# A decoder of four batches: first mixture in plain F32, buffers and banks of its own, second mixtures last

### What does this kernel compute?

```python
x = _layernorm(x + _L0_attn_ref(x, ...))    # 16 heads, each token looks at its 7 neighbours
x = _layernorm(x + _L0_xattn_ref(x, ...))   # tanh(feature + text) for 77 text keys, softmax, gate
x = _layernorm(x + _L0_ffn_ref(x, ...))     # first mixture: top 2 of 8 experts, below
x = _layernorm(x + _L1_attn_ref(x, ...))    # scores of 512 keys, the 32 largest kept
x = _layernorm(x + _L1_xattn_ref(ctx_1024, ctx_1024, x, ...))   # softmax over 77 keys
x = _layernorm(x + _L1_ffn_ref(x, ...))     # second mixture: 8 experts and a shared one, gelu

def step(acc, inputs):                       # first mixture, one expert
    gup, dn, ce = inputs
    g, u = jnp.split(x @ gup.T, 2, axis=-1)
    acc = acc + ce[:, None] * (jax.nn.silu(g) * u @ dn.T)
    return (acc, None)
```

### Which lines change?

The first mixture multiplies one plain F32 copy of a transposed tile with plain F32 weights, one product where there were three; the low halves, their subtractions and the eight splits of these weights go. What this frees in SBUF gives tiles, gathered rows, gated and hidden rows, the tanh attention's softmax and the rank scratch tiles of their own. Banks are dealt out anew: transposed tiles and transposed hidden rows share bank 5, and bank 6 serves attentions. Down products stand one step earlier. Which engine does the sums of the tanh attention changes, and the list is a new one, in which all second mixtures come at the end. One load more (gup_sb) at the start takes the place of eight staged ones.

The diff, cut to its core; the first part shows the sums, the part of the old list that held the first second mixtures, and the end of the new one:

```diff
-SUMS = (" vvvvvvvv      v   vvvv v      v    vv  ",
-        "               v   vvvv vvvv   g  g     ",
-        "  v        g         g    v      g      ",
-        "       g v  g g              g   g      ")
+SUMS = (" vvv vvgv      vvv   vvvvv v v       v  ",
+        "                                        ",
+        "vggg g                                  ",
+        "               g g g             vg     ")
...
-halves.0 t router.0 route.0 gpr route_exp.0 weigh.0 tprrtgprgp rho_rows.2 t rho_turn.2 g rho_shift.2 tgt rho_exp.2
-gate_sums.2.0 gttg gate_sums.2.1 gt gate_sums.2.2 tggtgttt pow.2 gate_apply.2 norm_a.2.2 ggtgguu turn_x2.2 u
-logits_x2.2 rank.2.0 rank.2.1 u gather.1.0 positions.2 place.2.0 share_exp.2 u place.2.1 project.3 u product.3.0
-product.3.1 gather.1.1 gather.1.2 gather.1.3 combine.1.0 product.3.2 product.3.3 value.3 scatter.2.0 combine.1.1
-scatter.2.1 score.3 rows.3 scatter.2.2 u to_tokens.3 u norm_b.1.1 shift.3.0 shift.3.1 exp.3 uu probability.3 u
-to_rows.3 u rest.3 spread.3.0 u spread.3.1 blend.3.0 spread.3.2 blend.3.1 spread.3.3 blend.3.2 blend.3.3 uu share.2
-output.3 keys.1 u scatter.2.3 norm_a.3.1 key_sums.1 turn.3 u turn_b.1.1 load_ctx.2 feature.3 fp.3 uurru kq.1 v1.1 r
...
+turn_b.2.1 tgt share.3 gtgtgtg kq.2 t v1.2 gtg kscore.2.0 kscore.2.1 keys.2 uu top.2.0.0 top.2.0.1 gather.3.0
+kscore.2.2 gather.3.1 kscore.2.3 top.2.0.2 uu gather.3.2 uuu top.2.0.3 u kept.2.0 context.2.0 top.2.2.0 uu gather.3.3
+u top.2.2.1 top.2.2.2 top.2.2.3 kept.2.2 uu key_sums.2 context.2.2 combine.3.0 u kout.2 uu norm_b.2.2 turn_b.2.2 uu
+xscore.2 weigh.1 halves.1 xshift.2 uu load_ctx.3 xexp.2 u residual.2.2 xturn.2 uu xout.2 xsum.2 xadd.2 uu norm_b.0.4
+uu norm_b.2.3 combine.3.1 u norm_b.3.1 turn_b.3.1 store.0 turn_b.2.3 u kq.3 v1.3 kscore.3.0 router.2 kscore.3.1 u
+route.2 route_exp.2 top.3.0.0 uu top.3.0.1 keys.3 uuu top.3.0.2 u top.3.0.3 uu halves.2 uuu residual.2.3 u weigh.2
+kscore.3.2 kscore.3.3 uuu top.3.2.0 u kept.3.0 top.3.2.1 top.3.2.2 top.3.2.3 context.3.0 kept.3.2 uuu key_sums.3
+context.3.2 u norm_b.1.4 kout.3 norm_b.3.2 uu turn_b.3.2 u xscore.3 xshift.3 residual.3.2 xexp.3 u xturn.3 u xout.3 uu
+xsum.3 xadd.3 u norm_b.3.3 u turn_b.3.3 halves.3 router.3 route.3 route_exp.3 uuu weigh.3 residual.3.3 norm_b.2.4
+store.1 store.2 uuuuuuuuuuuuuuuuuu norm_b.3.4 store.3
...
-X_GROUPS = ((0, 1), (1, 4), (4, 8), (8, 10), (10, 12), (12, NT))
-X_RING = 8
+X_GROUPS = ((0, 1), (1, 4), (4, 8), (8, NT))
...
-WEIGHT_PARTS = E + ((E + 1) * I1 + 1023) // 1024
+WEIGHT_PARTS = ((E + 1) * I1 + 1023) // 1024
...
-        gup_hi = sb("gup_hi", E * 2 * I0, F32R)
-        gup_lo = sb("gup_lo", E * 2 * I0, F32R)
+        gup_sb = sb("gup_sb", E * 2 * I0)
...
-        feat = sb("feat", S)
+        feats = [sb(f"feat{k}", S) for k in range(2)]
...
-        x_hi = sb("x_hi", 2 * 128, F32R)
-        x_lo = sb("x_lo", 2 * 128, F32R)
+        x2T_sb = sb("x2T_sb", S)
+        x_tiles = sb("x_tiles", NT * 128)
+        x_cols = sb("x_cols", 2 * 128)
+        gated_sb = sb("gated_sb", 2 * S)
+        hid_sb = sb("hid_sb", 2 * S)
+        picked_sb = sb("picked_sb", 2 * T * 128)
+        rho_e_sb = sb("rho_e_sb", T * KP)
+        rho_m_sb = sb("rho_m_sb", T * KP)
+        r0_scratch = sb("r0_scratch", 2 * T * E * E)
...
+        near_bank = [(P[0], P[1], P[2]), (P[4], P[5], P[3]), (P[0], P[1], P[6]), (P[0], P[1], P[6])]
+        mix_bank = [(P[0], P[1]) if b < 2 else (P[6], P[6]) for b in range(B)]
+        cross_bank = [P[6] if b == 0 else P[2] for b in range(B)]
...
+        gated = [span(gated_sb, k * S, S) for k in range(2)]
+        hid_T = [span(hid_sb, k * S, S) for k in range(2)]
+        hid6 = [span(a_big, k * C1 * S, C1 * S) for k in range(2)]
...
+            eng.dma_start(gup_sb[:, :], gup).then_inc(tail_weights_in, 16)
             eng.dma_start(down_sb[:, :], down).then_inc(tail_weights_in, 16)
...
             def half(b, n):
...
-                    if done + i >= 1:
-                        eng.wait_ge(xT_lo_ready, done + i)
-                    eng.transpose(tile(P[5], i % 2), tile_rows[b][i], ident).then_inc(xT_psum, 1)
+                    if done + max(i - 2, 0) >= 1:
+                        eng.wait_ge(hT_ready, done + max(i - 2, 0))
+                    if i >= 1:
+                        eng.wait_ge(xT_ready, done + i)
+                    eng.transpose(P[5][:, 0:128], tile_rows[i], ident).then_inc(xT_psum, 1)
 
                 def mix_up(i, h):
                     if h == 0:
-                        eng.wait_ge(xT_lo_ready, done + i + 1)
+                        eng.wait_ge(xT_ready, done + i + 1)
                     if i >= 1:
                         eng.wait_ge(gated_ready, 2 * (done + i - 1) + h + 1)
-                    part = slice(h * E * I0, (h + 1) * E * I0)
-                    hi = gup_hi[:, part][:, bass.ds(at_of[i], I0)]
-                    lo = gup_lo[:, part][:, bass.ds(at_of[i], I0)]
-                    mm(P[3 + h][:, :], xT_hi[i % 2], hi, start=True, stop=False)
-                    mm(P[3 + h][:, :], xT_hi[i % 2], lo, start=False, stop=False)
-                    mm(P[3 + h][:, :], xT_lo[i % 2], hi, start=False, stop=True).then_inc(gu_psum, 1)
+                    part = gup_sb[:, h * E * I0:(h + 1) * E * I0]
+                    mm(P[3 + h][:, :], x_col[i % 2], part[:, bass.ds(at_of[i], I0)], start=True, stop=True)\
+                        .then_inc(gu_psum, 1)
 
                 def turn_h(i):
                     eng.wait_ge(gated_ready, 2 * (done + i + 1))
-                    if done + i >= 1:
-                        eng.wait_ge(hT_ready, done + i)
+                    eng.wait_ge(xT_ready, done + min(i + 3, NT))
                     for c in range(C0):
-                        last = eng.transpose(tile(P[6], c), tile(gated[b][i % 2], c), ident)
+                        last = eng.transpose(tile(P[5], c), tile(gated[i % 2], c), ident)
                     last.then_inc(hT_psum, 1)
 
                 def mix_down(i):
...
                         eng.wait_ge(y_ready, done + i)
                     for c in range(C0):
                         w = down_sb[:, c * 128:][:, bass.ds(at_of[i], 128)]
-                        last = mm(tile(P[7], i % 4), tile(hid_T[b][i % 2], c), w, start=(c == 0), stop=(c == C0 - 1))
+                        last = mm(tile(P[7], i % 4), tile(hid_T[i % 2], c), w, start=(c == 0), stop=(c == C0 - 1))
                     last.then_inc(y_psum, 1)
 
                 if n == -1:
                     eng.wait_ge(offsets_ready, b + 1)
                     if b == 0:
-                        eng.wait_ge(tail_weights_in, 32)
-                        eng.wait_ge(split_done, WEIGHT_PARTS)
+                        eng.wait_ge(tail_weights_in, 48)
                         eng.wait_ge(fp_ready, 2)
-                    if b >= 2:
-                        eng.wait_ge(part6_ready, PARTS)
                     expert(0)
                     turn_x(0)
                     return
                 if h == 0 and i + 1 < NT:
                     expert(i + 1)
                     turn_x(i + 1)
+                if h == 1 and 1 <= i <= NT:
+                    turn_h(i - 1)
                 if i < NT:
                     mix_up(i, h)
-                if h == 1 and 1 <= i <= NT:
-                    turn_h(i - 1)
-                if h == 0 and 3 <= i <= NT + 2:
-                    mix_down(i - 3)
+                if h == 0 and 2 <= i <= NT + 1:
+                    mix_down(i - 2)
...
             def up(b, n):
...
-                        eng.wait_ge(y_ready, NT * (B if b >= 1 else 2))
+                        if b == 0:
+                            eng.wait_ge(y_ready, NT * B)
+                            eng.wait_ge(split_done, WEIGHT_PARTS)
+                            eng.wait_ge(r_step, 1)
...
             def gate_tile(b, n):
...
-                    act(xT_hi[i % 2], tile(P[5], i % 2), ACT.Copy).then_inc(xT_hi_ready, 1)
+                    act(x_col[i % 2], P[5][:, 0:128], ACT.Copy).then_inc(xT_ready, 1)
...
-                def halves_x(i):
-
-                    eng.wait_ge(xT_hi_ready, done + i + 1)
-                    tt(xT_lo[i % 2], tile(P[5], i % 2), xT_hi[i % 2].bitcast(F32), ALU.subtract).then_inc(xT_lo_ready, 1)
-
-                if n == -1:
-                    halves_x(0)
-                    return
-                if i < NT:
-                    at = gated[b][i % 2][:, h * 256:(h + 1) * 256]
+                if 0 <= n < 2 * NT:
```

More of the change, by code:

```diff
@@ L100 @@
[L100 to L114, removed]
@@ L135 @@
[L135 to L139, removed]
@@ new lines @@
+SEQUENCE = """
+project.0 product.0.0 product.0.1 product.0.2 product.0.3 value.0 input.0 split.0 split.1 score.0 rows.0 to_tokens.0
+shift.0.0 shift.0.1 exp.0 probability.0 to_rows.0 rest.0 spread.0.0 spread.0.1 blend.0.0 spread.0.2 blend.0.1
+spread.0.3 blend.0.2 blend.0.3 output.0 norm_a.0.1 turn.0 feature.0 fp.0 rsrsrsrpprsr load_a.1 srs project.1 rp
```

(116 more changed lines are left out.)

241 lines of the change are left out of this document (110 added, 131 removed).

### What did one profiled run look like?

How to read it: one execution, slowest core, us unless ns; L and a number is a source line. 1 busy time by engine, 2 the same in 40 slices (tenths; PEclk the granted TensorE clock), 3 DMA queues, 4 the chain that set the end, 5 groups by cost and what they waited for, 6 DMA issues and landing times.

```text
span 713.1 us, 11312 instructions
## 1 busy us (share of the span) xinstructions
PE 606.7 (85%) x3636; PEld 421.8 (59%) x3636; DVE 501.7 (70%) x1492; ACT 414.7 (58%) x791; POOL 146.8 (21%) x138
## 2 busy tenths in 40 slices
PE   4567999899777889999799899983678999999895
PEld 1342433267646356677498476762357888878785
DVE  3758867556876597677766997567598656798644
ACT  2128989986340789976445998960233575444542
POOL 1000002620164013202810231405400105101100
PEclk9579999999998889999999999995689999999898
DMA  8721111101011200100100100001100101000000
GB/s 283 290 79 45 60 30 42 60 12 30 27 49 28 64 2 8 31 25 25 48 10 3 45 20 20 26 23 29 60 5 19 34 27 30 1 1 16 0 17 15
DMA packets 29320, 29.28 MB, mean 41 GB/s; under 512 B 5193, under 2 KB 24529, under 8 KB 29009
## 3 DMA queue, kind: packets, MB, share of 16 engines
q1 hardware_dynamic: 27216, 24.36, 10.9%
q0 software_dynamic: 2048, 4.20, 1.9%
HBM read 19.51 MB, written 9.04 MB: 40 GB/s over the span
## 4 chain that ended last, share of the span: by engine, by line
PE 59%; DVE 19%; issue 8%; ACT 7%; POOL 3%; DMA 2%; SPq 1%; another core or an unknown queue 0%; POOLq 0%; DVEq 0%; ACTq 0%
PE bank L813 7%; PE bank L1058 6%; PE bank L915 6%; PE bank L782 4%; PE bank L897 3%; PE bank L898 3%; PE bank L899 3%; PE bank L906 3%; PE bank L1000 2%; DVE b_big L1592 2%; ACT a_big L1136 2%; DVE top L1589 2%; PE bank L704 2%; PE bank L705 2%; PE bank L706 2%
## 5 line engine op out<-in xcount | busy, mean ns | idle before, releaser
L1136 ACT ACTIVATE a_big<-feat,txt_cols 128x512 f32<-128x512 f32 x230 | 148.4, 714 | 2.1 <-PE bank L813 1.7
L813 PE MATMUL bank<-a_big,score_pad 128*32 128x512 f32 x616 | 108.7, 620 | 4.9 <-ACT a_big L1136 2.6
L897 PE MATMUL bank<-gup_hi,x_hi 128*128 x120 | 58.7, 489 | 2.1 <-DVE b_big L1557 1.2
L1254 ACT ACTIVATE a_big<-bank,cols_sb 128x512 f32<-128x512 f32 x54 | 37.0, 688 | 40.1 <-PE bank L706 37.5
L1748 POOL TENSOR_TENSOR b_rstd<-b_var,neg_half 128x4 f32<-128x4 f32 x16 | 16.5, 1030 | 209.7 <-DVE b_var L1285 209.6
L1058 PEld LDWEIGHTS bank<-rw_sb,a_big 128*128 128x128 f32 x432 | 53.7, 197 | 2.5 <-issue 0.3
L1058 PE MATMUL bank<-rw_sb,a_big 128*128 128x128 f32 x432 | 54.2, 281 | 0.0
L813 PEld LDWEIGHTS bank<-a_big,score_pad 128*32 128x32 f32 x616 | 19.4, 109 | 55.3 <-ACT a_big L1136 22.4
L1767 POOL TENSOR_SCALAR a_big<-feat,txt_cols 128x512 f32<-128x512 f32 x20 | 31.3, 1576 | 88.6 <-PE bank L813 88.6
L898 PE MATMUL bank<-gup_lo,x_hi 128*128 x120 | 48.5, 404 | 0.0
L899 PE MATMUL bank<-gup_hi,x_lo 128*128 x120 | 48.2, 402 | 0.0
(11 more groups left out here) (297 smaller groups left out, 1409.4 us busy)
## 6 DMA issues: line engine op xcount, KB each, us to landing
b_big<-gup SPq DMA_DIRECT2D x8, 512.0 KB, 5.0
y_rows<-b_big SPq DMA_DIRECT2D x45, 64.0 KB, 1.5
down_sb<-down SPq DMA_DIRECT2D x1, 2048.0 KB, 10.7
x_rows<-b_y SPq DMA_DIRECT2D x2, 960.0 KB, 10.4
rw_sb<-rw SPq DMA_DIRECT2D x1, 1152.0 KB, 10.3
b_big<-x_rows SPq DMA_DIRECT2D x6, 192.0 KB, 2.5
a_qT<-x_T SPq DMA_DIRECT2D x4, 256.0 KB, 2.8
a_tok<-x_tok SPq DMA_DIRECT2D x4, 256.0 KB, 3.0
```

Of the source, the lines that this page charges most:

```text
L813: last = mm(P[2][32 * j:32 * j + 32, :], score_pad[:, 31 - i:63 - i], ring[k % RING], start=(i == 0), stop=(KCOL * (i + 1) + j >= KEYS))
L897: mm(P[3 + h][:, :], xT_hi[i % 2], hi, start=True, stop=False)
L1136: act(ring[(k + j) % RING], feat[:, :], ACT.Tanh, bias=txt_cols[:, c:c + 1])\
```

### How fast was the old version?

| what | value |
|---|---|
| median time of 3 runs | 720.09 us |
| time of the profiled execution | 714.99 us |
| its span | 713.1 us |
| mean granted clock of TensorE | 0.927 |
| TensorE, VectorE, ScalarE, GpSimd busy | 85%, 70%, 58%, 21% |
| chain that ended last: TensorE, VectorE, issue, ScalarE | 59%, 19%, 8%, 7% |
| low half of a tile (VectorE, x_lo), 60 times | 16.9 us busy, 282 ns each |
| transposes of tiles on TensorE (60): idle ahead, of it ended by x_lo | 9.0 and 8.9 us, 6.0 and 7.5 us |
| splits of the gate weights on VectorE (8 casts, 8 subtractions) | 5.5 and 9.8 us |

### What did the forecast say?

The prediction took TensorE as the limit in the middle of the kernel, idle where an attention's serial VectorE work stands alone. Its sum was 720 + 20 - 10 - 4 - 27 - 6 = 693 us, range 660 to 722.

### Did it help?

The kernel now needs 6.5% less time.

The changed kernel takes 673.67 us (median of 10 runs, 672.39 to 677.86), the kernel before 720.31 us in 10 runs: a ratio of 0.935, 95% interval 0.9313 to 0.9388, that is 46.6 us less. The profiled execution took 676.66 us with a span of 674.9 us. The two profiled executions are only 38.2 us apart, since the one of the kernel before was a short one (714.99 us) and the one of the changed kernel a long one.

What follows compares the result with a forecast made beforehand.

Steps and rivals of the forecast that it cites:

- The arithmetic costs TensorE 20 us: First mixture on TensorE: 120 plain F32 products, each 0.165 us longer than three products with halves, cost about 20 us more.
- The low halves give back 10 us: Tiles' low halves: dropping 60 VectorE subtractions removes most of the 13.5 us TensorE's transposes waited, counted as 10 us.
- the splits 4 us: Weight splits of the first mixture: VectorE drops 15.3 us of them, of which 4 us may have lain on the path.
- The filling of two holes gives 33 us: TensorE idle at 200:240 and 480:520: second mixtures kept for the end fill 27 of 33 us; clock gives 6 us more.
- 6 us for the clock: Window 480:520: its 17 us of work would run at a higher granted clock, 6 us less.
- The way to the other side: Shared bank: 60 tiles pass TensorE and ScalarE in turn, 0.5 us lost each (30 us), ending near 735 us; slower 0.19.

### Why was the prediction right in its direction and too small in its size?

The prediction was 693 us, with a range of 660 to 722, and the kernel took 673.67 us. The fall was forecast as 27 us and is 46.6 us.

**Main cause.** In the new list the neighbourhood attentions of batches 2 and 3, chains of small VectorE steps with little for TensorE and ScalarE, run beside the tanh attention of the batch before, and the second mixtures stand beside the last two attentions. Each place was undone by itself. With those two attentions put back as blocks behind the tanh attention, and all else as changed, the kernel took 742.17 us instead of 673.67. With the second mixtures 20 steps later, so that none stood beside the attention of batch 2, it took 699.94 us. The two losses, 68 and 26 us, are more than the whole gain and don't add up: the blocks stood with nothing beside them, while the old order had tiles of the first mixture in one pause of the tanh attention and a second mixture in the other. So 68 us is no measure of what this move gave, and which of the two places gave more is not shown. What they share is TensorE's idle time: 106.4 us before, 68.3 us after, with the same 607 us busy. The equal busy time hides two changes: with the new arithmetic alone, in the old order, TensorE was busy 629.3 us at a mean granted clock of 0.919 (in a long execution, 732.94 us), and in the new order the same 3516 instructions took 606.6 us at 0.941.

**The arithmetic costs TensorE 20 us: about twice too dear.** The prediction said that one F32 product takes 0.165 us longer than three passes on halves, so that 120 of them cost 20 us. It had 0.945 us for a product from a row of the chain of waits, 1.89 us for two; that row runs to the end of the second product, for which ScalarE waits, and not to the start of TensorE's next work, so it is not a sum of two steps. The same chain of the kernel before has two other F32 products of 512 columns just ahead of it, at their step (start, duration, instructions):

```profile
390.38 0.86 PE bank L969 x2
391.24 0.86 PE bank L970 x2
```

In the timelines, from its first start to the start of TensorE's next work, the median step is 0.78 us for three passes in the kernel before and 0.86 us for a product in the changed one. That is 0.08 us more, about 10 us for 120 products (an estimate from the two medians). With three passes put back into the changed kernel, on one tile and one copy of the weights, so without low halves and the work of making them, the time fell by 8.9 us, to 664.82 us. The Trainium skill says in "FP8 and Floating Point Precision", section "TensorE Precision Notes", that true FP32 takes four passes through the array; the chain of waits of the changed kernel shows 0.86 us for a product and 0.23 us for one F32R pass of the same 512 columns, 3.7 times as long, which is close to it.

**The low halves give back 10 us and the splits 4 us: the sum came out, partly by luck.** The prediction's terms of the arithmetic (20 - 10 - 4) make 6 us more. With the arithmetic alone in the old order the kernel took 728.04 us, 0.89% (0.46 to 1.33) above the kernel before, about 6 us. But a cost near 10 us leaves about 4 us given back, not 14. In that run's trace the 13.5 us in which TensorE's transposes of tiles had waited for a low half are gone, and with other waits they stand idle 6.2 us instead of 17.6; TensorE's whole idle time fell by only 4.6 us, from 106.4 to 101.8, as other waits grew. What the splits gave was not measured apart.

**The filling of two holes gives 33 us: this is the step that failed.** The prediction saw the holes at 200 to 240 and 480 to 520 us and gave both to the second mixtures, 27 us of idle time and 6 us for the clock. The changed kernel is 46.6 us below the kernel before although its arithmetic costs 6, so order, buffers and banks together gave about 53 us. The hole at 200 us could not be filled by second mixtures: their first product starts at 503.3 us in the changed kernel. It closed because tanh work of the batch before now runs beside the neighbourhood attention: ScalarE is busy 36.09 us of 200 to 240 instead of 9.75. The prediction never looked at that: the diff shows the new banks of the neighbourhood attentions, and the trace before shows the tanh scores pausing from 171 to 250 and from 316 to 404 us. Moving a second mixture into the hole at 480 us, in the old kernel with the new arithmetic, brought nothing (735.61 us against 728.04): the hole moved to 320 to 400 us, where the neighbourhood attention of batch 3 lost its filling. The hole at 480 us also held the gate and the routing of batch 3, which the new list has among tiles of the first mixture; what that gave was not measured apart.

**The way to the other side, a bank shared by tiles and hidden rows, cost little.** It was priced at 0.5 us for each of 60 tiles, 30 us, for an end near 735 us; with the prediction's other terms, and half of the 33 us of filling, it comes to about 740. After the change TensorE's list of waits has for products of the first mixture:

```profile
PE bank L903 <- ACT hid_sb L1170: 6.2, 3, 4.6
...
PE bank L887 <- ACT x_cols L1163: 0.4, 1, 0.4
```

These are down products that wait for their hidden rows, 6.2 us, and a gate or up product that waits for its tile, 0.4 us; they are not waits for the bank. At the transposes that write the shared bank the list has 5.6 us for a DMA and 0.2 us for gated rows, and no wait until ScalarE has left the bank. The weight loads of the tile transposes did wait for that, 9.1 us in 13 waits, without leaving TensorE's products idle. So the price was small as far as the waits show; the bank was not undone by itself.

**What stays open.** Banks and buffers were not undone one by one. In the code, the old projection of batches 2 and 3 waits until the tanh scores of the batch before have left the banks that they share, and the new one has another bank in the place of the scores' bank; that the new order needs this is read from these waits and was not tried. Why the 68 us are more than the idle time that came back was not measured apart.

### What carries over to other kernels?

Before pricing a new order, list for each engine the stretches in which it pauses, and ask which steps of the old order wait for a bank or a buffer there; here the new order uses a bank that was freed by letting two short uses share one, and what the bank alone is worth was not measured. A filling that is taken from one hole opens that one, so count fillings and holes together, as the run with one mixture moved showed (nothing gained). Price a product by the step from its start to the next one's start: by the mean durations of the two pages three passes (0.489 + 0.404 + 0.402 us) look dearer than F32 (2 x 0.610 us), by steps they are cheaper (0.69 to 0.78 against 0.86 to 0.95 us). A row of the chain that ends in another engine's wait runs to the last product's end and is not a sum of steps: 1.89 us for two products there, 0.86 us for one just ahead of it.

### What did the runs show of the hardware?

In these runs idle stretches cost TensorE twice. With the two attentions put back as blocks, the same 3516 matmuls were busy for 632.6 us instead of 606.6, at a mean granted clock of 0.923 instead of 0.941; idle time rose by 39.2 us and busy time by 26.0. Two F32 products of 512 columns in the second block, from the timeline of that run (start, duration, engine, line, operation):

```profile
292.22 1.06 PE L724 MATMUL bank<-a_qT,square_sb 128*128 128x512 f32 x2
...
302.86 1.92 PE L730 MATMUL bank<-a_qT,square_sb 128*128 128x512 f32 x2
```

The first follows dense work; the second, behind waits for VectorE, takes nearly twice as long, as at the lower of the two clock levels, 1.2 instead of 2.4 GHz. The Trainium skill's page "TensorE: Matmul & The Clock Gate", section "What's actually happening", says that "the default state is throttled, and activity releases the throttle"; the trace agrees: the two blocks, with 14.4 and 15.5 us idle, have a granted clock of 0.85 and 0.77, and the stretch from 280 to 320 us of the changed kernel, with none, has 1.00. How much of the 26.0 us is the clock, and how much is that overlapping products are counted apart when they stand alone, no run here separates.
